# Attention and ternary feed-forward on eight cores: the order of weight loads, masks and weight preparation

## What was changed

- The weights of the projections are loaded in two column halves each, with a semaphore for each half, in the order query, key, value; the first loads of `x` wait until the value weights have landed, and the first block loads go out after the output weights instead of ahead of them.
- Step -2 projects the queries of chunks 0 and 1; step -1 projects no queries.
- VectorE applies the masks of `U` and of `B`, and the normalisation, ahead of all of the step's sums or quantisations, instead of between two parts of them.
- The sums lie in steps 0 to 13, seven in each (before: steps -2 to 11); the quantisations in steps 14 to 31 (before: 12 to 31). ScalarE takes one block early and its others late in the step, and a third of the quantisations instead of a fifth.
- Four buffers `p0in` instead of three.

```diff
-def sums_at(i, slot):
-    lo = 7 * (i + 2) + 4 * slot
-    return range(min(lo, 96), min(lo + (4, 3)[slot], 96)) if i < 12 else range(0)
+def sums_at(i):
+    return range(min(7 * i, 96), min(7 * i + 7, 96)) if i >= 0 else range(0)
-def quants_at(i, slot):
-    lo = 5 * (i - 12) + 3 * slot
-    return range(min(lo, 96), min(lo + (3, 2)[slot], 96)) if i >= 12 else range(0)
+def quants_at(i):
+    lo, hi = (min(max(k - 14, 0), 18) * 96 // 18 for k in (i, i + 1))
+    return range(lo, hi)
 def on_act(n):
-    return n % 7 in (1, 3, 5) if n < 96 else (n - 96) % 5 == 2
+    return n % 7 in (1, 3, 5) if n < 96 else n % 3 == 2
+def q_chunks(i):
+    return [0, 1] if i == -2 else [] if i == -1 else [i + 2] if i + 2 < NC else []
...
-    NP0 = 3
+    NP0 = 4
...
# sync
+            e.wait_ge(d_wv[1], 16)
             x_load(0)
             x_load(1)
             for i in range(NC):
-                w8_stores(i, 0)
...
                 if i + 2 < NC:
                     x_load(i + 2)
-                w8_stores(i, 1)
+                w8_stores(i)
...
# gpsimd
+            def w_load(dw, sb, dr):
+                for r in range(2):
+                    sl = slice(r * 512, (r + 1) * 512)
+                    eng.dma_start(out=sb.ap().rearrange("p (ic c) -> p ic c", ic=8)[:, :, sl],
+                                  in_=dr.rearrange("(ic p) c -> p ic c", p=128)[:, :, sl]
+                                  ).then_inc(dw[r], 16)
...
             xT_load(0)
-            w_load(0, wq_sb, wq_d)
-            w_load(1, wk_sb, wk_d)
-            w_load(2, wv_sb, wv_d)
-            for n in range(NP0 - 1):
-                unit_load(n)
+            w_load(d_wq, wq_sb, wq_d)
+            w_load(d_wk, wk_sb, wk_d)
+            w_load(d_wv, wv_sb, wv_d)
             for i in range(-2, NC + 1):
                 if i == -2:
                     xT_load(1)
                 elif i % 2 == 1 and (i + 3) // 2 < 16 and i > 0:
                     xT_load((i + 3) // 2)
-                pump(i, 0)
                 if i == -2:
-                    w_load(3, wo_sb, wo_d)
+                    w_load(d_wo, wo_sb, wo_d)
+                    for n in range(NP0 - 1):
+                        unit_load(n)
                 if i >= 1:
                     rsqrt(i - 1)
-                pump(i, 1)
+                pump(i)
...
# tensor, proj_T; v_proj and wo likewise
-                e.wait_ge(dw, 16)
...
                 for r in range(2):
                     b = take(kind, c, r)
+                    e.wait_ge(dw[r], 16)
...
-                if far:
-                    proj_T("Q", i + 2, wq_sb, d_w[0], t_Q, s_Q)
+                for c in q_chunks(i):
+                    proj_T("Q", c, wq_sb, d_wq, t_Q, s_Q)
...
# vector
-                if i == 12:
+                if i == 14:
                     scales_end()
-                pump(i, 0)
                 if 0 <= i + 1 < NC:
                     masked("B", i + 1, bts, t_B, v_B, (t_X, 2 * (i + 1)))
                 if i >= 1:
                     normalise1(i - 1)
-                pump(i, 1)
-                if i == 11:
+                pump(i)
+                if i == 13:
                     scales_begin()
...
# scalar; pump(i, True) stands where pump(i, 0) stood, pump(i, False) where pump(i, 1) stood
+            def pump(i, early):
+                mine = ([(unit_sum, u) for u in sums_at(i) if on_act(u)]
+                        + [(unit_q, u) for u in quants_at(i) if on_act(96 + u)])
+                for unit, u in (mine[:1] if early else mine[1:]):
+                    unit(u)
```

More of the change, by code:

```diff
@@ L74, in bank_table @@
         use("U", i, 4)
-        if i == 12:
+        if i == 14:
             use("sum", 0, 1)
-        use("Q", i + 2, 2)
+        for c in q_chunks(i):
+            use("Q", c, 2)
         use("B", i + 1, 4)
@@ L121, in build_program @@
         d_trium, d_ident = sem("d_trium"), sem("d_ident")
-        d_w, d_xT = sems("d_w", 4), sems("d_xT", 2)
+        d_wq, d_wk, d_wv, d_wo = sems("d_wq", 2), sems("d_wk", 2), sems("d_wv", 2), sems("d_wo", 2)
+        d_xT = sems("d_xT", 2)
         d_x, d_s1 = sems("d_x", 3), sems("d_s1", 3)
@@ L245, in x_load, with w8_stores @@
                               ).then_inc(d_x[c % 3], 16)
-            def w8_stores(i, slot):
-                for u in quants_at(i, slot):
+            def w8_stores(i):
+                for u in quants_at(i):
                     if u >= 64:
@@ L310, in gpsimd @@
             e = Lane(eng)
-            def w_load(k, sb, dr):
-                eng.dma_start(out=sb.ap().rearrange("p (ic c) -> p ic c", ic=8),
-                              in_=dr.rearrange("(ic p) c -> p ic c", p=128)).then_inc(d_w[k], 16)
+            def w_load(dw, sb, dr):
[4 more added lines that the diff above has]
+                                  ).then_inc(dw[r], 16)
             def xT_load(cp):
@@ L334, in unit_load, with pump @@
                               ).then_inc(d_p0[n % NP0], 16)
-            def pump(i, slot):
-                for u in sums_at(i, slot):
+            def pump(i):
+                for u in sums_at(i):
                     unit_load(u + NP0 - 1)
-                for u in quants_at(i, slot):
+                for u in quants_at(i):
                     unit_load(96 + u + NP0 - 1)
@@ L413, in v_proj @@
             def v_proj(c):
-                e.wait_ge(d_w[2], 16)
                 xo = (c % 2) * 128
@@ L417, in v_proj @@
                     b = take("V", c, r)
+                    e.wait_ge(d_wv[r], 16)
                     for ic in range(8):
@@ L513, in wo @@
             def wo(c):
-                e.wait_ge(d_w[3], 16)
+                e.wait_ge(d_wo[0], 16)
+                e.wait_ge(d_wo[1], 16)
                 e.wait_ge(s_O, 2 * c + 2)
@@ L543, in tensor @@
                 if far:
-                    proj_T("K", i + 2, wk_sb, d_w[1], t_K, s_K)
+                    proj_T("K", i + 2, wk_sb, d_wk, t_K, s_K)
                 if cur:
@@ L895, in scalar @@
                 cur, nxt, far = i >= 0, 0 <= i + 1 < NC, i + 2 < NC
-                if far:
+                for c in q_chunks(i):
                     e.wait_ge(t_O, 2 * i)
-                    copies("Q", i + 2, qT[(i + 2) % 3], t_Q, s_Q)
-                pump(i, 0)
+                    copies("Q", c, qT[c % 3], t_Q, s_Q)
+                pump(i, True)
                 if far:
@@ L918, in scalar @@
                     copy_T("xT", i + 1, x2T, t_XT, s_XT)
-                pump(i, 1)
+                pump(i, False)
                 if far:
```

## The program it belongs to

```python
# attention, step t, per head
k_C = k_t @ C_QV
G += outer(k_t, k_C);  S_K += outer(k_t, k_t);  C_QV += outer(q_t, v_t)
o_t = q_t @ (S_K @ C_QV - G)          # then @ W_o
x = layernorm(x + attention(x))
# feed-forward: every weight and activation quantised
scale = 1.0 / clip(mean(abs(w)), 1e-5)
wq = clip(round(w * scale), -1, 1) / scale
xq = clip(round(x * s), -128, 127) / s,  s = 127 / max(abs(x), axis=-1)
x = layernorm(x + down(silu(gate(x)) * up(x)))
```

## Where the time went without the edit

| what | value |
|---|---|
| median of 3 runs | 2210.2 us |
| the profiled execution | 2210.34 us |
| its span, slowest core | 2208.8 us |
| TensorE (PE) busy | 2007.3 us, 91% |
| VectorE (DVE) busy | 1143.9 us, 52% |
| ScalarE (ACT) busy | 784.6 us, 36% |
| read from HBM | 172.13 MB |

### Profiler output for the unedited kernel

The page is one execution under the profiler, slowest core; times in us unless marked ns, Lnnn a source line. Parts: engine busy times, 40 slices in busy tenths (PEclk is TensorE's granted clock), DMA queues, the critical chain, the costliest instruction groups (busy, mean ns, idle before and its releaser), DMA issues.

```text
span 2208.8 us, 40291 instructions; the slowest of 8 cores (2185.8 to 2208.8 us)
## 1 busy us (share of the span) xinstructions
PE 2007.3 (91%) x15602; PEld 1101.2 (50%) x15602; DVE 1143.9 (52%) x1693; ACT 784.6 (36%) x1047; POOL 176.4 (8%) x344
## 2 busy tenths in 40 slices
PE   2388888899999876999999999999999999999998
PEld 2266666676766642444444444444444444444443
DVE  0255555677777673454454454454454454445443
ACT  0254555555555541323223222222322322322321
POOL 1112221112111110000000000000000000000000
PEclk9699999999999987999999999999999999999999
DMA  9766877667676653211211211211211211211221
GB/s 166 180 177 197 221 202 203 174 188 193 179 204 190 191 156 125 58 39 47 68 39 39 67 48 39 67 48 39 67 48 39 68 48 39 63 53 39 53 44 48
DMA packets 207707, 229.28 MB, mean 104 GB/s; under 512 B 141344, under 2 KB 161952, under 8 KB 207008
## 3 DMA queue, kind: packets, MB, share of 16 engines
q0 software_dynamic: 48448, 117.45, 21.5%
q1 hardware_dynamic: 159072, 109.24, 16.7%
HBM read 172.13 MB, written 37.75 MB: 95 GB/s over the span
## 4 chain that ended last, share of the span: by engine, by line
PE 76%; DMA 7%; DVE 7%; issue 4%; another core or an unknown queue 3%; ACT 2%; POOL 0%; DVEq 0%; POOLq 0%; SPq 0%; ACTq 0%
PE pg L585 20%; PE pu L585 20%; PE pd L595 20%; PE pb L419 5%; PE pb L519 3%; DMA p0in<-wg 3%; DMA p0in<-wd 2%; DVE uts L670 2%; DVE p0lo L634 1%; DVE bts L670 1%; PE pb L496 1%; PE pb L488 1%; DVE bn L685 1%; DMA w_hbm<-p0w 1%
## 5 line engine op out<-in xcount | busy, mean ns | idle before, releaser
L585 PE MATMUL pg<-wgs,xqT 128*128 128x512 fp8e4 x2048 | 486.9, 381 | 4.9 <-DVE xqT L749 4.9
L756 DVE SCALAR_TENSOR_TENSOR ht<-pu,xsc,ht 128x512 f32<-128x512 f32 x256 | 192.2, 751 | 576.3 <-PE pu L585 576.3
L942 ACT ACTIVATE ht<-pg,cons,xsc 128x512 f32<-128x512 f32 x256 | 198.9, 777 | 818.6 <-PE pg L585 818.6
L585 PE MATMUL pu<-wus,xqT 128*128 128x512 fp8e4 x2048 | 484.2, 379 | 0.0
L595 PE MATMUL pd<-wds,hqT 128*128 128x512 fp8e4 x2048 | 447.1, 379 | 0.0
L585 PEld LDWEIGHTS pu<-wus,xqT 128*128 128x128 bf16 x2048 | 200.7, 98 | 242.5 <-issue 1.6
L595 PEld LDWEIGHTS pd<-wds,hqT 128*128 128x128 bf16 x2048 | 200.4, 98 | 241.7
L585 PEld LDWEIGHTS pg<-wgs,xqT 128*128 128x128 bf16 x2048 | 199.5, 98 | 241.1 <-issue 8.6
L949 ACT ACTIVATE ht<-ht,cons,hsc 128x1024 f32<-128x1024 f32 x128 | 148.5, 1231 | 129.7 <-DVE hsc L775 129.7
L624 DVE TENSOR_REDUCE p0acc<-p0in 128x1 f32<-128x1024 f32 x55 | 66.7, 1213 | 206.0 <-DMA p0in<-wg 124.8
L761 DVE TENSOR_REDUCE amp<-ht 128x1 f32<-128x1024 f32 x128 | 156.2, 1221 | 13.6 <-DVE ht L756 0.5
(11 more groups left out here) (91 smaller groups left out, 1763.5 us busy)
## 6 DMA issues: line engine op xcount, KB each, us to landing
p0in<-wg POOLq DMA_DIRECT2D x64, 512.0 KB, 6.2
p0in<-wu POOLq DMA_DIRECT2D x64, 512.0 KB, 6.2
p0in<-wd POOLq DMA_DIRECT2D x64, 512.0 KB, 6.2
x_c<-x SPq DMA_DIRECT2D x32, 512.0 KB, 6.7
s_hbm<-x_c SPq DMA_DIRECT2D x32, 512.0 KB, 6.4
s1x<-s_hbm SPq DMA_DIRECT2D x32, 512.0 KB, 3.2
y<-r2t SPq DMA_DIRECT2D x32, 512.0 KB, 2.9
xTb<-xT POOLq DMA_DIRECT2D x16, 512.0 KB, 9.9
```

The costliest lines, as they stand in the source:

```text
L585: mm = eng.matmul(ps[n % 2][:], xqT[c % 2][:, ic * 128:(ic + 1) * 128], ws[:, co:co + 512], start=(ic == 0), stop=(ic == 7))
L756: eng.scalar_tensor_tensor(hsl, pu[n % 2][:], xsc[:, 2 * (c % 4) + 1:2 * (c % 4) + 2], hsl, ALU.mult, ALU.mult).then_inc(v_h, 1)
L942: eng.activation(ht[c % 2][:, p * 512:(p + 1) * 512], pg[n % 2][:], AF.Silu, bias=CZERO, scale=xsc[:, 2 * (c % 4):2 * (c % 4) + 1]).then_i ...
```

## Forecast, written ahead of the run

TensorE was taken to bound the kernel almost throughout, starting late and waiting for masks in the attention stage. The terms 50 + 35 - 30 = 55 us gained gave 2155 us, range 2125 to 2188.

## On the chip

Change in run time: -1.5%.

The changed kernel takes 2184.57 us (median of 6 runs) against 2220.64 us for the kernel before in the same comparison: the ratio is 0.9853, 95% interval 0.9826 to 0.988. It is faster, by about 1.5%, some 33 us. Where runs had one die at a lower clock they are left out of the ratio, but not out of the medians.

A forecast was written before the change was run, and what follows sets the result against it.

The forecast's parts named there:

- The likeliest case: Whole kernel: faster by over 2%, chance 0.67; within 2% had 0.28 and slower 0.05.
- 50 us from the earlier start: Startup: with only 6.5 MB of needed loads ahead, steady steps begin at 50 to 58 us, about 50 us gained.
- 35 us from the masks: Steady steps: most of TensorE's 64.3 us of second-mask waits goes, part returns as other waits; 35 us gained.
- 30 us given back for the moved sums: Steady steps: sums from startup add 34 us of transfers; a fourth buffer helps a little, so 30 us given back.
- The quantisation in 18 steps: Later attention steps: quantisation gets 18 steps instead of 20, which TensorE should cover; no time counted.
- The way to a slower kernel: Sum steps: VectorE's single block of sums holds buffers late, each of 14 steps stretches 8 to 9 us: about 2235 us.

## Looking back

### Why the prediction was right in its direction and too large

The prediction was 2155 us, a gain of 55 us: 50 from an earlier start, 35 from fewer waits on the mask, less 30 for sums that move out of startup. Measured were 2184.57 us, a ratio of 0.9853, and 27.1 us on the mean core of the profiled executions. The likeliest case, faster by over 2%, didn't come. On the mean core the start, up to the first output projection, gave 31.8 us instead of 50; the steps from there to chunk 25 gave 17.5 where the sum had 5 for all steps (35 less 30); and the six steps after chunk 25 took back 25.9, which the sum had at nothing. So two misses are in part covered up by a third.

**The main cause of the measured gain** is that the sums have left startup. Before, ScalarE and VectorE stood at block loads in steps -2 and -1 (VectorE 82.0 us, ScalarE 30.1 us for blocks of the gate weights alone), with the key copies and the first mask behind them. After, chunk 0's output projection starts 31.8 us earlier on the mean core. With the sums alone put back into startup it started 27.7 us later again, the steps to chunk 14 took 9.3 us less, and the whole kernel was back at 0.9966 of the kernel before: 20.6 of the mean core's 27.1 us were gone.

**The main cause of the shortfall** is the staging of quantised down weights, 25.9 us between the output projections of chunks 25 and 31. With a third staging tile alone this stretch took 127.1 us instead of 147.2 (121.3 before the change), the waits for staged stores fell from 66.3 to 29.0 us, and the kernel reached a ratio of 0.9778. Two tiles were no such trouble before the change (29.5 us of waits); the new order of the blocks made them one.

Step by step:

- *50 us from the earlier start.* The size was nearly right at the point named: the scores of chunk 0 start at 60.75 us instead of 108.98, 48.2 us earlier. That is luck, as the mechanism was wrong. I put it down to transfers that weren't needed, with all three weights landed at 39 to 45 us, at the 168 GB/s of the kernel before. They landed at 55.79 us, at 136 GB/s, and had landed at 58.19 us before, when they stood ahead of the block loads already. What held the start were copies and masks behind block sums. And 13.8 us of the 48 are lost in step 0 on core 1, 6.37 to the second load of the transposed input, queued behind the weights, 7.41 to key copies behind ScalarE's first block.
- *35 us from the masks.* TensorE's waits on the second mask, that of the first product's scores, did vanish (64.3 to 1.2 us), and much of them returned as a wait for the transposed keys (8.6 to 53.1 us), as the step said. But the place of the masks is not what made the steps shorter: with VectorE's old order put back and four load buffers kept, the stretch from chunk 0 to 14 took 318.4 us, against 314.6 as changed and 334.8 before. So the masks' place is worth 3.8 us there.
- *30 us given back for the moved sums, the fourth buffer a little help.* This was mis-sized. Moving the sums cost 9.3 us: the stretch from chunk 0 to 14 took 305.3 us with the sums put back into startup and 314.6 with them in the steps. Even so it fell by 20.2 us against the kernel before, at 230 GB/s instead of 204 (200 to 300 us). The fourth buffer is no small term but the condition of the whole: with three buffers and all else as changed the stretch took 395.1 us and the kernel 2279.66 us, 3.1% slower than before.
- *The quantisation in 18 steps, "which TensorE should cover".* This is the step that failed, counted as nothing and worth 25.9 us. The rate of blocks is not the main trouble, as a third tile gave back 20.1 us at the same rate, but the ring they pass: in steps 27 and 31 ScalarE's early block takes the tile that VectorE's first block of the same step fills late, and the copies that TensorE waits for stand behind it. With only these two blocks moved to the late place the stretch fell to 131.3 us.
- *The way to a slower kernel.* I had VectorE's single block of sums at the end of a step hold the buffers until late and each of 14 steps stretch by 8 to 9 us. With three buffers the steps did stretch, by 80.5 us over 14 steps, 5.8 us a step, and the fourth buffer is what kept it away. But the single block is not the cause: with the sums split around the mask as before and three buffers the stretch took 432.1 us, 37.0 more.

For the staging waits there were two readings, too few tiles and a late place of the stores in sync's order. A third tile takes away over half of them (66.3 to 29.0 us), though two were enough before the change (29.5 us); 15.9 us of the 25.9 hang on ScalarE's early block in two steps. The stores are not issued later than before: from a block's being written to the issue of its store a mean of 1.05 us passes in the changed kernel and 1.21 us in the kernel before (32 stores on each of 8 cores). On this place the Trainium skill ("DMA: Bandwidth & Descriptors", Anatomy of one DMA) says that any semaphore wait happens on the issuing sequencer before dispatch. The trace agrees that sync's order can delay a store: in step 27 one goes out at 692.99 us, 1.07 us after its block was complete (690.64 + 1.28), right behind the load of x. That is small beside the 5.25 us from there until ScalarE could go on.

What stays open: why three buffers, enough before, are so far from enough in the new arrangement (ScalarE's split, or GpSimd's loads behind its wait for statistics); what a fourth buffer alone would give the kernel before; where the last 5.8 us go that the third tile leaves between chunks 25 and 31 (127.1 against 121.3 us); and what the halves of the weight loads are worth by themselves.

### What to carry to other kernels

Before an engine takes work early in its program order, follow every resource of that work back to who frees it: a ring of two tiles makes block `u` wait for block `u - 2`, and where that block belongs to another engine's late part of the same step, the early place is a stall for all that stands behind it. Optional work that waits for a load doesn't belong ahead of copies on the path, above all while the first weights are still on their way. And price a buffer together with the order of its consumers: here the order was worth 37 us with three buffers and 4 with four.

### What the runs showed that was not expected

- One load buffer of 512 KB decided between 1.5% faster and 3.1% slower, by way of VectorE: the end of a step stands at a load, and the residual addition behind it frees TensorE's accumulator (74.4 us in 19 waits).
- "Double-buffer for performance" is the advice of the Trainium skill ("Trainium Kernel Development and Optimization", Best Practices). The trace agrees only as far as the spacing allows: with two tiles the writers stood 66.3 us at the stores of 32 blocks, with three 29.0 us, the stores' median time to landing being 3.9 us in both. With two tiles and the order of blocks of the kernel before they stood 29.5 us.
- In the first 60 us the changed kernel moves 136 GB/s at a DMA share of 1.04, the kernel before 168 GB/s at 0.98. The weight loads now have half as long rows, and among the packets up to 130 us those under 2 KB rose from 2832 to 12065. That the halves are the cause was not isolated.
- With the give-back reduced, part of it moved on: with the third tile the stretch from chunk 31 to the end was 5.5 us longer, with ScalarE's two early blocks moved 8.8 us; TensorE's wait for the first quantised rows ahead of the second stage was 21.9 and 26.0 us on the slowest cores of these runs, 15.2 us in the changed kernel.
